# First chunk's normalising on ScalarE and router sums on GpSimd, batch 0's projection inside the last three attention groups, and two mixing runs a group

### Which function is being tuned?

```python
x = L0_attn_x                                   # (2, 1024, 256), float32
x = x + 0.5 * ffn(layernorm(x))                 # first FFN
x = x + attention(layernorm(x))                 # 16 heads of 16, softmax over 1024 keys, LoRA projections
x = x + 0.5 * ffn(layernorm(x))                 # second FFN, same weights

def ffn(h):
    queries = (h @ W_q).reshape(2, n, 64)
    routing = einsum('tnd,tdk->tnk', queries, keys)           # 64 scores on each of two axes
    scores2, idx2 = top_k(routing, 8)
    all_scores = scores2[0][:, :, None] + scores2[1][:, None, :]
    scores, pk = top_k(all_scores.reshape(n, 64), 8)          # 8 of 512 experts
    ew = silu(einsum('nh,nkh->nk', h, down_embed[indices])) * softmax(scores)
    return silu(h @ gate_w) * (h @ up_w) @ down_w + einsum('nk,nkh->nh', ew, up_embed[indices])
```

### Which lines change?

In the first FFN, pairs 2 to 7 of the first normalising go to ScalarE as `rstd * x + shift`, with a small shift computed by VectorE, and the router sums of chunk 0 go to GpSimd; VectorE copies all four early pairs for the router. In attention, the mixing of steps 0 and 1 stands behind the scores of step 2, so a group has two runs of mixing, where it had three. Batch 0's output projection starts in group 13 (before: 14), its product stands in group 14, and its norm, turning and router choice in groups 14 and 15; the first feature half of batch 1 is turned and multiplied in group 15. The last group's output is written straight from PSUM, batch 1's two tiles are normalised one at a time, and the router choice of batch 1 stands behind unit 0. The products that are there only to keep TensorE busy grow from 7 to 4 and 12.

```diff
 
+def shift_on_vector(v, n, some, batch):
+
+    v.wait_ge(n.rstd_done, batch + 1)
+    v.scalar_tensor_tensor(out=some(n.shift), in0=some(n.mean[:, :]), scalar=-1.0, in1=some(n.rstd[:, :]),
+                           op0=ALU.mult, op1=ALU.mult).then_inc(n.shift_done, 1)
+
+
+def normalize_on_scalar(act, n, x_sb, q, tiles, batch):
+
+    act.wait_ge(n.shift_done, batch)
+    act.wait_ge(n.turned, q - 1)
+    for i, t in enumerate(tiles):
+        act.activation(n.xn[:, q % 2, i, :], x_sb[:, t, :], ACT.Identity, bias=n.shift[:, t:t + 1],
+                       scale=n.rstd[:, t:t + 1]).then_inc(n.xn_done, 1)
+
+
 def turn_on_tensor(pe, n, q, bank, ident):
 
     pe.wait_ge(n.xn_done, (q + 1) * PAIR_TILES)
...
 
     def copy_on_vector(self, v, i, bank):
 
         v.wait_ge(self.turned, i + 1)
-        v.tensor_copy(self.columns[:, i % 2, :, :].rearrange("p k q -> p (k q)"), bank[:, 0:DIM]
+        v.tensor_copy(self.columns[:, i, :, :].rearrange("p k q -> p (k q)"), bank[:, 0:DIM]
                       ).then_inc(self.columns_done, 1)
 
-    def product_on_tensor(self, pe, i, bank):
-        pe.wait_ge(self.columns_done, i + 1)
-        if i == 0:
-            pe.wait_ge(self.whole_done, 1)
-        if i >= 2:
-            pe.wait_ge(self.x_done, i - 1)
-        for k in range(KT):
+    def product_on_tensor(self, pe, i, ks, bank):
+        for k in ks:
             out = pe.matmul(bank[:, 0:DIM], self.columns[:, i % 2, k, :], self.w[:, k, :],
...
     LO_AT = {5: 4, 6: 5, 9: 6, 10: 7}
-    XN_AT = {4: 4, 5: 5, 6: 6, 7: 7}
+    XN_AT, SHIFT_AT = {2: 4, 3: 5, 6: 6, 7: 7}, 1
     SPLIT_AT = {u: u + 3 for u in range(9)}
...
         weights.round_on_scalar(act, "gate0")
-        for q in range(FULL_ON_VECTOR):
+        for q in range(2):
+            normalize(q + 2)
             high_parts(q)
         weights.round_on_scalar(act, "up0")
-        for q in range(FULL_ON_VECTOR, EARLY_PAIRS):
+        for q in range(2, EARLY_PAIRS):
             high_parts(q)
-            routes_out(q - FULL_ON_VECTOR)
-        for j in range(EARLY_PAIRS - FULL_ON_VECTOR, EARLY_PAIRS):
+            routes_out(q - 2)
+        for j in range(EARLY_PAIRS - 2, EARLY_PAIRS):
             routes_out(j)
         weights.round_on_scalar(act, "late0")
         for u in range(UNITS_ALL):
...
+            if u in XN_AT:
+                normalize(XN_AT[u])
             if u in HI_AT:
                 high_parts(HI_AT[u])
             if post_step(u, POST_HI) is not None:
...
             weights.subtract(pool, piece)
+
+        def pair_sums(jp):
+
+            pool.wait_ge(rows_out, jp + 1)
+            for h in range(2):
+                pool.tensor_tensor(sums[:, jp, h, :, :],
+                                   routes[:, jp, 0, h, 0:GRID_ROWS].unsqueeze(2).broadcast_to([P, GRID_ROWS, KEYS]),
+                                   routes[:, jp, 1, h, :].unsqueeze(1).broadcast_to([P, GRID_ROWS, KEYS]),
+                                   ALU.add).then_inc(sums_done, 1)
 
         def expert_grid(c, jp):
 
...
             if u == 1:
-                split("up1")
                 for quarter in (2, 3):
                     deviations_on_gpsimd(pool, n, power, lambda a, q=quarter: pairs_across(a, q), 1)
+                split("up1")
+            if u in (3, 4):
+                pair_sums(u - 3)
             if 2 <= u < 9:
                 split(f"late{u - 1}")
             if u >= UNITS and u % UNITS == POST_RSTD:
...
                             r(c, jp)[:, 1, h, :].unsqueeze(1).broadcast_to([P, GRID_ROWS, KEYS]),
-                            ALU.add).then_inc(scored, 1)
+                            ALU.add).then_inc(sums_done, 1)
 
         def score_keys(c, jp):
             j = 2 * c + jp
             v.wait_ge(rows_out, j + 1)
...
-            pair_sums(c, jp, 0)
+            if c:
+                pair_sums(c, jp, 0)
             for b in range(2):
                 for h in range(2):
                     v.max(best[:, jp, b, h, :], r(c, jp)[:, b, h, :]).then_inc(scored, 1)
-            v.wait_ge(scored, j * SCORE_STEPS + 5)
+            v.wait_ge(scored, j * SCORE_STEPS + 4)
...
         def copy_full(q):
             v.wait_ge(n.turned, q + 1)
+            if q >= 2:
+                v.wait_ge(rows_done, q - 1)
             v.tensor_copy(full[:, q % 2, :, :, :], by_halves(turn_bank(q))).then_inc(first_full, 1)
 
         def look(c):
@@ -1119,14 +1148,15 @@
         normalize(0)
         normalize(1)
 
-        for q in range(FULL_ON_VECTOR):
-            copy_full(q)
-        for q in range(FULL_ON_VECTOR):
-            normalize(q + 2)
+        shift_on_vector(v, n, lambda a: pairs_across(a, 1), 1)
+        copy_full(0)
+        copy_full(1)
+        for q in range(2):
             low_parts(q)
+            copy_full(q + 2)
+        low_parts(2)
         look(1)
-        for q in range(FULL_ON_VECTOR, EARLY_PAIRS):
-            low_parts(q)
+        low_parts(3)
         for u in range(UNITS_ALL):
             if u - 1 in KEY_AT:
                 proj.low_on_vector(v, KEY_AT[u - 1], front_place("key", KEY_AT[u - 1]))
...
                 low_parts(post_step(u, POST_LO))
-            if u in XN_AT:
-                normalize(XN_AT[u])
+            if u == SHIFT_AT:
+                shift_on_vector(v, n, lambda a: tiles_across(a, 1), 3)
             if u >= UNITS and u % UNITS == POST_VAR:
                 c = u // UNITS - 1
                 v.wait_ge(keep["stats_done"], TILES + (c + 1) * CT)
...
@@ -1622,7 +1653,7 @@
                 pool.wait_ge(mine.xn_done, MINE_TILES)
                 pool.tensor_tensor(xq[:, :, :], xq[:, :, :], bias_o[:, :].unsqueeze(1)
                                    .broadcast_to([P, MINE_TILES, DIM]), ALU.add).then_inc(x_biased, 1)
-            if g == GROUPS - 2:
+            if g == FINISH_AT:
                 deviations_on_gpsimd(pool, mine, keep["minus_half"][:, 0:MINE_TILES], lambda a: a[:, 0:QT], BATCH)
             write_out(g)
             if g % 2 == 0 and g + 4 < GROUPS:
...
 
-        def project_first_batch(g, st):
-
-            if (g, st) == (GROUPS - 2, 1):
+        def project(g, st):
+
+            out = attn["out"]
+            if (g, st) == (FINISH_AT, 0):
                 pe.wait_ge(pair_max, DOUBLES * MAX_UNITS)
-                project.update_on_tensor(pe, max_ps[:, 1, 1, :])
+                projection.update_on_tensor(pe, max_ps[:, 1, 1, :])
                 pe.wait_ge(group_out, GROUPS // BATCH)
                 for i in range(QT):
-                    project.turn_on_tensor(pe, i, attn["out"][:, i, :], max_ps[:, 0, i, :], ident)
-            elif (g, st) == (GROUPS - 1, 0):
+                    projection.turn_on_tensor(pe, [(out[:, i, :], k) for k in range(KT)], max_ps[:, 0, i, :], ident)
+            elif (g, st) == (FINISH_AT + 1, 0):
+                pe.wait_ge(projection.whole_done, 1)
+                pe.wait_ge(projection.columns_done, QT)
                 for i in range(QT):
-                    project.product_on_tensor(pe, i, max_ps[:, 1, i, :])
+                    projection.product_on_tensor(pe, i, (0, 1), max_ps[:, 1, i, :])
+            elif (g, st) == (FINISH_AT + 2, 0):
+                pe.wait_ge(mine.xn_done, MINE_TILES + QT)
+                mine.turn_own(pe, BATCH, 0, max_ps[:, 0, 0, 0:DIM], ident)
+                pe.wait_ge(attn["chosen_set"], MINE_TILES)
+                mine.choose_routers(pe, BATCH, 0, max_ps[:, 0, 0, DIM:], attn["chosen"])
+                pe.wait_ge(group_out, GROUPS - SLOTS)
+                projection.turn_on_tensor(pe, [(out[:, i, :], 0) for i in range(QT, MINE_TILES)], max_ps[:, 0, 1, :], ident)
+            elif (g, st) == (FINISH_AT + 2, 2):
+                pe.wait_ge(projection.columns_done, QT + 1)
+                for i in range(QT, MINE_TILES):
+                    projection.product_on_tensor(pe, i, (0,), max_ps[:, 1, i % QT, :])
 
         pe.wait_ge(proj.lo_done, PROJECTED - 1)
         for kind, i in FRONT:
@@ -1828,9 +1873,12 @@
                 if st == OUT_TURN_AT and g:
                     turn_out(pe, g - 1)
                 score_step(g, st)
-                project_first_batch(g, st)
-                if g or st:
-                    mix(*divmod(g * len(STEPS) + st - 1, len(STEPS)))
+                project(g, st)
+                if g and st == 0:
+                    mix(g - 1, len(STEPS) - 1)
+                if st == len(STEPS) - 1:
+                    for early in range(st):
+                        mix(g, early)
         mix(GROUPS - 1, len(STEPS) - 1)
 
     @block.scalar
...
                     copy_mixed(g - 1)
+                if (g, st) == (FINISH_AT + 2, 1):
+                    act.wait_ge(projection.out_ready, QT)
+                    projection.copy_on_scalar(act, QT, projection.columns[:, :, 0, :],
+                                              max_ps[:, 0, 1, 0:QT * P].rearrange("p (i q) -> p i q", i=QT))
             for i in again_beside(g):
                 weights.round_again(act, i, again)
```

(184 more changed lines are left out.)

41 lines of the change are left out of this document (23 added, 18 removed).

### What does the profiler show before the change?

One profiled execution on the slowest core, in us unless ns is written; L12 is line 12 of the kernel. 1 busy time (PEld: TensorE's weight loads), 2 busy tenths in 40 slices (PEclk: granted clock), 3 DMA queues, 4 the chain that ended last, 5 costly groups with the idle time before them and its releaser, 6 DMA issues.

```text
span 417.1 us, 7727 instructions; the slowest of 8 cores (406.7 to 417.1 us)
## 1 busy us (share of the span) xinstructions
PE 394.9 (95%) x2894; PEld 330.2 (79%) x2894; DVE 289.3 (69%) x630; ACT 175.9 (42%) x373; POOL 118.2 (28%) x166
## 2 busy tenths in 40 slices
PE   6899988999999999999999989899999999979996
PEld 6777777988898878988899967577677777647896
DVE  2779998887598966989655677564655655325685
ACT  1453535322243233423234333355666657633342
POOL 0646451041002233021100052004245336641320
PEclk9699999999999999999999977789999999859999
DMA  7910131042000100001304093830820003300000
GB/s 160 280 55 26 52 109 30 1 157 96 2 1 2 50 2 26 2 0 52 151 16 188 2 251 97 338 106 2 289 117 2 2 5 102 102 0 0 2 2 27
DMA packets 17622, 30.23 MB, mean 72 GB/s; under 512 B 1968, under 2 KB 9520, under 8 KB 17584
## 3 DMA queue, kind: packets, MB, share of 16 engines
q1 hardware_dynamic: 14720, 20.82, 16.5%
q10 hardware_dynamic: 2672, 8.39, 6.0%
q0 software_dynamic: 192, 0.52, 0.4%
HBM read 18.98 MB, written 10.75 MB: 71 GB/s over the span
## 4 chain that ended last, share of the span: by engine, by line
PE 78%; DVE 11%; issue 3%; ACT 3%; DMA 2%; POOL 1%; SPq 0%; DVEq 0%; ACTq 0%; POOLq 0%
PE front_ps L1792 6%; PE front_ps L1759 6%; PE ffn_gate_ps L49 5%; PE ffn_gate_ps L51 5%; PE ffn_gate_ps L50 5%; PE ffn_out_ps L744 5%; PE ffn_out_ps L746 5%; PE ffn_out_ps L745 5%; PE ffn_up_ps L51 3%; PE ffn_up_ps L49 3%; PE ffn_up_ps L50 3%; PE max_ps L1717 2%; PE max_ps L1707 2%; PE front_ps L49 2%; PE front_ps L1655 2%
## 5 line engine op out<-in xcount | busy, mean ns | idle before, releaser
L839 ACT ACTIVATE ffn_tanh<-ffn_gate_ps 128x512 f32<-128x512 f32 x48 | 28.7, 599 | 111.3 <-PE ffn_gate_ps L51 111.3
L1071 DVE SCALAR_TENSOR_TENSOR ffn_gated<-ffn_tanh,ffn_gate_ps 128x512 f32<-128x512 f32 x48 | 32.8, 684 | 33.8 <-ACT ffn_tanh L839 33.8
L744 PE MATMUL ffn_out_ps<-block,ffn_hidden_hi 128*128 128x256 f32 x192 | 55.5, 289 | 0.1
L746 PE MATMUL ffn_out_ps<-block,ffn_hidden_lo 128*128 128x256 f32 x192 | 53.5, 279 | 0.0
L745 PE MATMUL ffn_out_ps<-block,ffn_hidden_hi 128*128 128x256 f32 x192 | 53.5, 279 | 0.0
L1850 ACT ACTIVATE probs<-front_ps 128x480 f32<-128x480 f32 (+1 forms) x96 | 46.4, 525 | 15.6 <-PE front_ps L1759 14.0
L1933 DVE TENSOR_REDUCE maxima<-max_ps 128x2 f32<-128x1024 f32 x32 | 38.9, 1222 | 15.5 <-PE max_ps L1707 15.0
L909 POOL TENSOR_TENSOR ffn_mix<-ffn_row_exp,ffn_expo 128x512 f32<-128x512 f32 x16 | 16.4, 1044 | 80.7 <-DVE ffn_row_exp L1038 80.7
L1062 DVE TENSOR_TENSOR ffn_hidden_lo<-ffn_hidden,ffn_hidden_hi 128x512 fp32r<-128x512 f32 x48 | 37.9, 789 | 0.1
L744 PEld LDWEIGHTS ffn_out_ps<-block,ffn_hidden_hi 128*128 128x128 f32 x192 | 36.0, 188 | 2.3 <-issue 1.0
L745 PEld LDWEIGHTS ffn_out_ps<-block,ffn_hidden_hi 128*128 128x128 f32 x192 | 36.2, 188 | 0.9
(11 more groups left out here) (324 smaller groups left out, 989.4 us busy)
## 6 DMA issues: line engine op xcount, KB each, us to landing
k_stack<-x_sb SPq DMA_DIRECT2D x12, 256.0 KB, 2.4
k_stack<-wide_blocks SPq DMA_DIRECT2D x12, 256.0 KB, 5.4
x_sb<-in_x SPq DMA_DIRECT2D x4, 512.0 KB, 9.6
k_stack<-v_rows SPq DMA_DIRECT2D x4, 512.0 KB, 5.7
x<-x_sb SPq DMA_DIRECT2D x4, 512.0 KB, 3.4
wide_blocks<-k_stack SPq DMA_DIRECT2D x1, 2048.0 KB, 9.3
k_pack<-k_stack ACTq DMA_DIRECT2D x1, 2048.0 KB, 10.7
ffn_xhi<-k_stack ACTq DMA_DIRECT2D x1, 2048.0 KB, 9.6
```

The source lines that it names most:

```text
L744: pe.matmul(out_tile(tt), x_hi, w_hi, start=False, stop=False)
L746: out = pe.matmul(out_tile(tt), x_lo, w_hi, start=False, stop=(m == UNITS - 1 and tt % 2 == 1))
L1071: v.scalar_tensor_tensor(out=gated[:, :], in0=tanh[:, u % 2, :], scalar=1.0, in1=gate_ps[:, u % 2, :], op0=ALU.add, op1=ALU.mult).then_inc ...
```

### How long did it take before?

| What | Value |
|---|---|
| Time, median of 3 | 417.46 us (416.82 to 418.99) |
| The profiled execution's own time | 418.87 us |
| Its span, slowest core (core 3) | 417.1 us, granted clock 0.955 |
| Spans of the 8 cores | 406.7 to 417.1 us |
| PE, DVE, ACT, POOL busy over the span | 95%, 69%, 42%, 28% |
| 40 to 50 us: PE, DVE, ACT, POOL busy | 9.27, 9.76, 4.56, 3.44 of 10 us |
| 360 to 370 us: PE, ACT busy, granted clock | 7.53, 4.87 of 10 us, 0.61 |
| 370 to 375 us: PE busy, granted clock | 4.57 of 5 us, 0.50 |
| 380 to 385 us: PE busy, granted clock | 4.62 of 5 us, 1.00 |
| First product of the second FFN's unit 0 | starts at 389.07 us |

### What did the forecast say?

The prediction took VectorE to bound the start and first chunk, and a late copy plus a half-clock projection the end; gains of 2.4, 4.5, 0 and 4.4 us sum to 11.3, giving 406.2, shaded to 407.0 us (403.0 to 412.5).

### Did it help?

Run time went down by 1.1%.

The changed kernel takes 413.58 us, median of 3 runs (413.29 to 413.65), against 417.46. The ratio is 0.9887, 95% interval 0.9843 to 0.9932: 1.1% faster, where 2.5% was forecast.

What follows compares the result with a forecast made beforehand.

Steps and rivals of the forecast that it cites:

- The start: Kernel start: normalisations of pairs 2 and 3 on ScalarE bring first gate product from 24.13 to 21.7 us, 2.4 gained.
- The first chunk: Chunk 0, up to first expert turn: sums and normalisations leaving VectorE cut TensorE's some 6 us of waiting by 4.5.
- The mixing runs in pairs: Attention groups: pairing saves some changes of tile shape but makes score banks wait for ScalarE in bursts; counted as zero.
- The end: End of attention: projection inside groups and shorter last chain put second block's first unit near 384.7 instead of 389.07, 4.4 us.
- The way to the other side: Attention, all 16 groups: scores outrun ScalarE's exponentials, 0.8 us each, TensorE's clock falls, time 420 us; chance of slower 0.06.

### Why the gain was less than half of the forecast

The changed kernel is 1.1% faster (413.58 against 417.46 us, ratio 0.9887, interval 0.9843 to 0.9932), where 2.5% was forecast. The cause of the gain: in the first chunk VectorE lost work that TensorE waited for (alone, this took 3.6 us off the mean span of four cores), and the mixing products, joined in pairs of runs, fill TensorE's column strips evenly (alone, 5.1 us). The cause of its being small: the start gained nothing, since two router copies came to VectorE for the two normalisations that left it (it is busy for 8.01 us ahead of the first gate product, and was for 7.85), and the third part, the projection and norm inside the last groups, gave nothing net as built. Let output n be the first product that folds group n's attention output. In the mean of the cores the third part takes 4.0 us out of the stretch from output 12 to output 15 and loses 4.5 around it, against a kernel with the pairing alone: 1.1 ahead of output 12, 1.7 between output 15 and the second FFN, and 1.7 in the second FFN. Ahead of the second FFN stand products that only keep TensorE busy. With their counts cut from 4 and 12 to 0 and 5 the stretch between the last output and the second FFN fell from 10.89 to 7.08 us on every core, 3.8 us, and on the four cores compared the granted clock stayed at 1.0 up to the last 0.3 us.

Between the two profiled executions the mean core gained 6.8 us, where the terms of the forecast add up to 11.3. The start gave 2.7 us less than its term, the first chunk 1.1 less and the end 1.1 less, and 1.7 were lost behind the end; attention up to output 11, counted as zero, gave 2.2.

Step by step, the forecast of 407.0 us (403.0 to 412.5) counted four terms:

1. The start: 2.4 us earlier, by two normalisations of 1.94 and 2.17 us moved from VectorE to ScalarE. This step failed: the first gate product lies at 22.8 us in the mean before and at 23.1 after. The forecast counted what leaves VectorE and not what the same edit gives it. Before, ScalarE copied the turned pairs 2 and 3 for the router; in the changed kernel VectorE does. The two normalisations that leave, on core 2 of the kernel before, where GpSimd was quiet:

```profile
15.44 0.73 DVE L144 TENSOR_SCALAR norm_xn<-x_sb,norm_mean,norm_rstd 128x256 f32<-128x256 f32 x2
...
16.69 0.73 DVE L144 TENSOR_SCALAR norm_xn<-x_sb,norm_mean,norm_rstd 128x256 f32<-128x256 f32 x2
```

   And the two copies that come, on core 3 of the changed kernel:

```profile
16.89 0.69 DVE L1134 COPY ffn_full<-ffn_up_ps 128x512 f32<-128x512 f32 x1 [0.84 <-PE ffn_up_ps L171]
...
18.29 0.69 DVE L1134 COPY ffn_full<-ffn_up_ps 128x512 f32<-128x512 f32 x1
```

   From GpSimd's first power of the norm to the first gate product VectorE is busy for 7.85 us on that core before and for 8.01 on this one after. The rest of the 1.94 and 2.17 us was not VectorE's own work. The four normalisations that stay in the changed kernel take 1.38 us on one core and 3.41 on another, and on a third the tiny operation behind them takes 2.31 us. From the timeline of the changed kernel, core 3 (start us, us, engine, line, operation, [idle before]):

```profile
11.70 1.38 DVE L145 TENSOR_SCALAR norm_xn<-x_sb,norm_mean,norm_rstd 128x256 f32<-128x256 f32 x4 [1.15 <-POOL norm_rstd L136]
13.00 0.16 DVE L152 SCALAR_TENSOR_TENSOR norm_work<-norm_mean,norm_rstd 128x4 f32<-128x4 f32 x1
```

   The same on core 4, with GpSimd:

```profile
11.96 3.41 DVE L145 TENSOR_SCALAR norm_xn<-x_sb,norm_mean,norm_rstd 128x256 f32<-128x256 f32 x4 [1.15 <-POOL norm_rstd L136]
...
12.87 2.35 POOL L269 TENSOR_TENSOR wide_blocks<-ffn_sums,wide_blocks 128x1024 fp32r<-128x1024 f32 x1
...
15.29 0.15 DVE L152 SCALAR_TENSOR_TENSOR norm_work<-norm_mean,norm_rstd 128x4 f32<-128x4 f32 x1
```

   And on core 6, where a split of GpSimd stands from 14.07 to 16.63 us:

```profile
14.34 2.31 DVE L152 SCALAR_TENSOR_TENSOR norm_work<-norm_mean,norm_rstd 128x4 f32<-128x4 f32 x1
```

   On core 4 VectorE's last normalisation, begun just behind GpSimd's weight split, lasts until 15.37 us, and the split until 12.87 + 2.35 = 15.22. The kernel before had the meeting at the later pairs of tiles, the changed one has it at the earlier pairs or at the shift of 128x4 elements that ScalarE's normalising needs. Over five kernels with the new start, 40 cores in all, the way from GpSimd's first power to the first gate product is 11.2 us without the meeting (28 cores) and 13.3 with it (12 cores), a mean of 11.8. Over two kernels with the old start, 16 cores, it is 10.8 without (5 cores) and 12.2 with it (11 cores), a mean of 11.8 too. So the meeting became rarer and dearer, and even without it the way is no shorter. That the copies are what makes up for the normalisations is read from these rows; no run took them away again. By the Trainium skill, "SBUF — State Buffer", section "SBUF: two separate sides", VectorE and GpSimd share a port pair that one instruction holds for its whole length, so that the other one blocks fully and doesn't slow in part; on VectorE's side this holds for operations with two inputs in SBUF, as the shift has, or in a mode that uses both ports. The trace agrees: 0.16 us became 2.31.

2. The first chunk: 4.5 us. It gave 3.4 in the mean of the changed kernel and 3.7 with this part alone. The mechanism held: of 40 us TensorE was busy for 39.0 in place of 35.7. The term was too large since there were only 4.3 us of waiting in that window, not the 6 assumed. Nor were the 8 us that left VectorE all its own work: of the four sums, counted at 1.2 us each, two take 1.22 and 1.78 us on the slowest core and two 0.68.

3. The mixing runs in pairs: zero. This was the largest miss on the good side: alone it took 2.0 us from output 0 to 11, 2.7 from there to output 15, and 5.1 of the mean span. The reason is not the change of tile shape, and the fewer changes weren't what counted. Products that write 32 columns each run beside one another on four strips, and a run takes as long as its fullest strip. Three key tiles with two passes load the strips with 4, 4, 2 and 2 products; joined with the next three it is 6 on each. The starts of the joined run's 24 products stand in six waves of four, 0.14 us apart. With the sixth key tile put on the other strip, so that the joined run has 8, 8, 4 and 4, it took 1.21 us instead of 0.95, and output 0 to 11 took 72.50 us instead of 69.64 (before: 71.64). The even filling is the whole gain; without it, pairing costs 0.9 us in that stretch. Two products more on the fullest strips thus cost 0.26 us, 0.13 each. By the Trainium skill, "TensorE: Matmul & The Clock Gate", section "Part 3: Packing small matmuls — row/col tiling", outputs that start at partitions 32j fall in distinct column groups and run at the same time; the trace agrees, with 24 products of 0.30 us each done in 1.02 us.

4. The end: 4.4 us earlier at the second FFN's first unit. From output 11 to that unit it was 36.5 us before and 33.2 after, 3.3 less, of which the pairing alone gives 2.3; behind it 1.7 us were lost again. Against the kernel with the pairing alone the moved projection is a loss of 0.7 us (62.2 and 62.9 us from output 11 to the end). Part of that is the clock: two of the eight cores had a fall of 6.8 us there, worth some 3 us each, and the other six took 62.1 us, so even there nothing was gained. The projection of 3.78 us at 1.2 GHz is gone, and so is the wait in front of it. But of the 5.4 us read as a wait, 365.06 to 370.43 us, TensorE was idle for 2.65 only and did mixing and score products in the rest. From the timeline of the kernel before, core 3:

```profile
370.43 0.80 PE L379 MATMUL max_ps<-norm_xn,weights_again 128*128 128x256 f32 x1 [2.65 <-DVE weights_again L369]
```

   The clock no longer falls on all eight cores near the end of attention; it does on two of eight, and on 17 of the 40 cores of the five kernels with the moved projection. What was left out is the step that failed: the diff raised the keep-busy products there from 7 to 16, counted as nothing, and 6.9 us of them stand on the last chain. A normalised tile done at 366.29 us had its turn at 368.74 because of them, and fewer of them made the stretch 3.8 us shorter. The other loss is a second FFN that starts with less done, 29.7 us where it took 28.0: the choice of the routers now stands behind its first unit, and GpSimd's router sums start 4.8 and 7.0 us behind its first product, where it was 2.5 and 4.1. Moving the choice ahead gave back 0.85 of the 1.7 us. The sums bring VectorE's meetings with GpSimd again. From the chain of the changed kernel, core 3:

```profile
375.20 1.08 DVE ffn_hidden_lo L2372
```

   And from its timeline, same core:

```profile
374.94 1.04 POOL L2303 TENSOR_TENSOR ffn_sums<-ffn_routes 128x512 f32<-128x512 f32 x1 [7.12 <-ACT ffn_routes L2271]
...
379.42 0.42 DVE L2372 TENSOR_TENSOR ffn_hidden_lo<-ffn_hidden,ffn_hidden_hi 128x256 fp32r<-128x256 f32 x1
```

   The same subtraction takes 0.42 us where GpSimd is quiet. On all eight cores it takes 1.07 us in the first unit and 1.29 in the second; in both it took 0.42 before. That these meetings make up the rest of the 1.7 us was not tried.

The way to the other side, score bursts that outrun ScalarE in all 16 groups at 0.8 us each, came true in the last three groups only, at 0.6 us each (an exponential of 0.58 us on the chain once a group). The groups before have enough work between the bursts.

The forecast was also made for one core, and the time is that of the slowest of eight. The mean core gained 6.8 us, the timed median 3.9 (4.7 by the ratio). The core that ended last in the profiled execution had granted clocks of 1.2 GHz for 13.7, 6.8 and 6.8 us, and took 11.9 us more than the best: 2.5 at the start and the rest in stretches with such a fall. The part of the gap between mean and slowest that the change itself brings can't be told from three runs; it stays open. The parts add up within a microsecond: alone they gave 3.6 and 5.1 us on four cores of one chip, 8.7 in all and 8.0 with the 0.7 of the third part taken off. On the same four cores the changed kernel with two key tiles exchanged in their order, which by the stretches costs it 0.2 us, gained 7.5, and the changed kernel itself 6.8 in its profiled execution on another chip.

### To carry to other kernels

Before an operation is moved because it is long, compare its duration with the same shape elsewhere in the trace: if it is longer than that, find what it waits for on another engine, since the next operation can inherit the wait; and count what the same edit puts on the relieved engine in its place. Products that only keep TensorE busy belong in a gap that is measured; give them the length from their start to the moment when the awaited data is there, and count them as chain time beyond it. Where small products share the array by columns, count products on the fullest strip and not products, and judge a change on all cores by stretches between fixed instructions before the slowest core's time is explained.

### What did the runs show of the hardware?

- A VectorE operation on 128x4 elements, 0.16 us alone, took 2.31 us beside a GpSimd subtraction of 2.56 us, and a subtraction of 128x256 on VectorE took 1.06 us instead of 0.42 beside a GpSimd sum of 1.04. Near the start they met on 12 of the 40 cores of the five kernels with the new start.
- On four column strips, 24 products that write 32 partitions by 160 elements each took 0.95 us from the first to the next product with 6 on each strip, and 1.21 us with 8 on the fullest; 12 products with 4 on the fullest took 0.67. The order among the strips changed 0.02 us.
- Identical cores of one execution differed by 11.9 us in their spans, and 9.5 of it stand in stretches where the granted clock fell to 0.5 for 6.8 or 13.7 us on the one core.
- Five keep-busy products ahead of the second FFN held the clock as sixteen did: on cores 0 to 3 it stayed at 1.0 there, and the second FFN took 29.7 us in both cases.
